# Attention scores in two halves of 64 key columns: a two-layer graph network on TensorE

## The chip, the core and the metric

The kernel runs on one core of one Trainium2 chip. A core has TensorE (matrix products), VectorE (DVE), ScalarE (ACT), GpSimd (POOL) and SyncE (SP), each with its own queue of instructions, and 16 DMA engines. The metric is the time of one launch in microseconds (us) on the device, as a median over runs. "The span" is the time from the first to the last instruction of one profiled execution.

## What is computed

For 8 graphs of 1024 nodes with 128 features, the kernel applies two pre-normed residual layers. The first takes the maximum over up to 25 neighbours of each node and a linear layer. The second is a masked transformer layer, and its attention is what matters here:

```python
allowed = (adj > 0) | (jnp.swapaxes(adj, 1, 2) > 0) | eye
qkv = x @ Wqkv.T + bqkv            # 8 heads of 16 features
scores = jnp.einsum('bhqd,bhkd->bhqk', q * scale, k)
scores = jnp.where(allowed[:, None], scores, -jnp.inf)
attn = jax.nn.softmax(scores, axis=-1)
ctx = jnp.einsum('bhqk,bhkd->bhqd', attn, v)
```

After it come the output projection, a norm, a feed-forward layer of 512 hidden columns and a second norm.

## The kernel before

Semaphores and a table of steps written by hand set the order. A loop over stages s from -3 to 8 has 32 steps n each (L1815, L1817). In a stage the attention of graph s runs, while its neighbours in the pipeline are worked on beside it: projections and linear layers of graph s + 1, neighbour lists and pooling of graphs s + 2 and s + 3, output projection and feed-forward of the earlier halves. The tables at the top of the file say at which step each piece stands. There are 8 graphs times 32 steps, 256 attention steps.

A step takes one tile of 128 keys, one half of 512 queries and one group of 4 heads. Each engine runs its own copy of the loop. On TensorE a step has three parts:

- `scores` (L1658 and on). For each head `a` of the four, the product of a 32-row strip of keys, `k[part, :]`, 128 key columns, with the same 32 rows of 512 queries goes to bank `a` of the PSUM tensor `sc` (L1673). A head has 16 features, and a strip has two heads' rows, of which the keys of the other head are zeroed. Keys are the weights that are loaded into the array, queries are streamed. The operands are f32. These products use tiles of 32 rows by 128 columns of the array, at four row positions. Then 16 products of 32 rows by 32 columns in bf16 add the mask, `barred`, to each quarter of each bank (L1677). The last mask of heads 1 and of heads 3 raises `s_scores`.
- `contexts` (L1681 and on). The products of the previous step's probabilities with the values of each head, in f32, 128 rows by 17 weight columns, go to four column positions of the PSUM tensor `cb` (L1693).
- whatever the tables put at this step: mask counts (L1602 to L1607), transposes (L1579, L1722, L1765), projections (L1731, L1800 to L1810), feed-forward (L1749, L1757).

ScalarE does two exponentials a step (L1469), each over two banks of `sc`, 128 by 1024 elements, into `probs`. There is one set of four banks, so the scores of step i wait until both exponentials of step i - 1 are done, and the exponentials wait for the scores and masks of their own step. The contexts of step i - 1 stand on TensorE behind the scores of step i. `wide_scores` (L1622) is a branch taken when the scores may be large; it isn't touched.

In the profile an f32 product has two records of a weight load (LDWEIGHTS, on the row "PEld") and two of a product (MATMUL, on "PE"), one pair for each of two passes; a bf16 product has one pair.

## Time and profile before

| | us |
|---|---|
| median of 3 runs | 1479.81 |
| lowest, highest run | 1477.68, 1483.33 |
| span of the profiled execution | 1257.3 |
| median less span | 222.5 |
| TensorE busy in the span | 1051.1 |
| ScalarE busy | 805.9 |
| VectorE busy | 809.0 |
| GpSimd busy | 737.5 |

The profile gives the span of the execution it was taken from; a total time of that execution isn't listed beside it. What lies around the span is taken here from the median of the runs. Busy time of TensorE counts a record from its start to a modelled end, and products overlap, so how long a group of products takes is read from starts and from the chain of work that ended last. [...] Times in the timeline are from the start of the span.

### The profile page before, as it was taken

The numbers are of one execution on the slowest core, as the hardware profiler recorded it, in microseconds if no ns is written. First come the engines' busy times: TensorE is split into PE (matmuls) and PEld (weight loads), VectorE is DVE, ScalarE is ACT, GpSimd is POOL, SyncE is SP. The second block draws the span as 40 slices with busy tenths as digits, with TensorE's granted clock in tenths as the row PEclk, the third lists the DMA queues.
The fourth block names the chain that finished last, engine by engine and source line by source line (L and its number), as shares of the span: only waits on it lengthen the run. The fifth ranks groups of instructions, "written<-read, shape, count | busy, mean of one in ns | idle before, by whom it ended". The sixth has DMA issues, their size and how long they took to land.

```text
span 1257.3 us, 29309 instructions
## 1 busy us (share of the span) xinstructions
PE 1051.1 (84%) x10998; PEld 407.3 (32%) x10998; DVE 809.0 (64%) x3062; ACT 805.9 (64%) x1031; POOL 737.5 (59%) x741
## 2 busy tenths in 40 slices
PE   0136687688993989999999999999999999999874
PEld 0122331243331433343434333434343334333222
DVE  7866887758778476977797869776364534122323
ACT  1221257677852767788878887888768756875541
POOL 4776677567777777777777777777777520000000
PEclk9556789899997899999999999999999999999996
DMA  6523336416322534353435343532242210000000
GB/s 188 167 69 105 93 103 158 147 53 137 119 83 80 140 85 135 104 121 85 131 112 115 87 129 107 120 86 62 78 69 71 55 52 18 18 3 10 10 9 8
DMA packets 95157, 110.77 MB, mean 88 GB/s; under 512 B 17081, under 2 KB 75969, under 8 KB 94977
## 3 DMA queue, kind: packets, MB, share of 16 engines
q1 hardware_dynamic: 68352, 62.67, 16.4%
q0 software_dynamic: 22816, 44.61, 15.6%
q8 instruction: 101, 1.65, 0.5%
q10 hardware_dynamic: 3808, 1.19, 0.4%
q14 instruction: 80, 0.65, 0.2%
HBM read 91.10 MB, written 12.85 MB: 83 GB/s over the span
## 4 chain that ended last, share of the span: by engine, by line
PE 63%; ACT 11%; DVE 9%; POOL 7%; issue 6%; DMA 3%; DVEq 0%; POOLq 0%; ACTq 0%; SPq 0%
PE sc L1673 20%; PE cb L1693 13%; ACT probs L1469 10%; PE sc L1677 7%; PE m L1749 5%; PE m L1757 4%; POOL nb_low L716 3%; POOL nb_low L694 3%; PE m L1579 2%; PE m L1602 2%; PE sc L1715 1%; DMA nb_low<-h_rows,lsorted 1%; PE m L1731 1%; PE m L1607 1%; PE m L1779 1%
## 5 line engine op out<-in xcount | busy, mean ns | idle before, releaser
L1469 ACT ACTIVATE probs<-sc 128x1024 f32<-128x1024 f32 x512 | 496.5, 1022 | 247.6 <-PE sc L1677 245.6
L694 POOL DMA_INDIRECT nb_low<-h_rows,lsorted x474 | 470.1, 992 | 172.3 <-issue 126.1
L1693 PE MATMUL cb<-probs,va 128*17 128x512 f32 x2048 | 272.3, 604 | 4.8 <-issue 4.1
L1673 PE MATMUL sc<-q_near,k_g 32*128 32x512 f32 x1024 | 147.8, 644 | 21.7 <-ACT probs L1469 18.5
L1673 PE MATMUL sc<-q_far,k_g 32*128 32x512 f32 x1024 | 149.6, 654 | 16.3 <-ACT probs L1469 15.9
L1016 DVE TENSOR_REDUCE agg<-nb_low 128x128 f32<-128x1024 f32 (+10 forms) x58 | 96.4, 1662 | 54.3 <-DMA nb_low<-h_rows,lsorted 31.5
L1677 PE MATMUL sc<-barred,negident 32*32 32x512 bf16 x4096 | 112.9, 388 | 0.3 <-issue 0.2
L830 DVE MAX8 cand<-keys 128x8 f16<-128x128 f16 x512 | 105.4, 279 | 2.2
L716 POOL DMA_INDIRECT nb_low<-h_rows,first_lists x80 | 80.1, 1001 | 42.5 <-issue 23.2
L1677 PEld LDWEIGHTS sc<-barred,negident 32*32 32x32 bf16 x4096 | 35.4, 88 | 198.6 <-issue 198.6
L1461 ACT ACTIVATE barred<-m 128x512 bf16<-128x512 f32 x128 | 73.4, 610 | 40.6 <-PE m L1607 40.6
L1480 ACT ACTIVATE m<-keys 128x1024 fp8e5<-128x1024 f16 x64 | 67.2, 1059 | 38.8 <-DVE keys L826 38.8
L826 DVE SCALAR_TENSOR_TENSOR keys<-adj_t,prio 128x1024 f16<-128x1024 int32 x64 | 80.2, 1253 | 10.4 <-DVEq L1023 6.6
L674 POOL DMA_INDIRECT pooled_rows<-agg,lsorted x56 | 61.3, 1094 | 26.5 <-issue 14.3
L1749 PE MATMUL m<-turned,w1T 128*128 128x512 f32 x128 | 65.3, 634 | 1.0 <-ACT turned L1453 1.0
L667 POOL DMA_INDIRECT neighbour_lists<-lst,rank_i x48 | 49.1, 1024 | 28.1 <-DVE rank_i L910 14.7
L1673 PEld LDWEIGHTS sc<-q_near,k_g 32*128 32x128 f32 x1024 | 40.6, 184 | 71.2 <-ACT probs L1469 44.2
L1757 PE MATMUL m<-wide_tiles,w2T 128*128 128x512 f32 x128 | 63.2, 618 | 0.0
L1673 PEld LDWEIGHTS sc<-q_far,k_g 32*128 32x128 f32 x1024 | 40.8, 186 | 64.3 <-ACT probs L1469 44.0
L694 POOL DMA_INDIRECT nb_high<-h_rows,lsorted x46 | 47.0, 1021 | 14.0 <-issue 12.5
L1693 PEld LDWEIGHTS cb<-probs,va 128*17 128x17 f32 x2048 | 34.1, 95 | 63.7 <-issue 63.0
L1493 ACT ACTIVATE wide_tiles<-m,b1c 128x512 f32<-128x512 f32 x64 | 44.0, 687 | 15.3 <-PE m L1749 13.8
(182 smaller groups left out, 1457.6 us busy)
## 6 DMA issues: line engine op xcount, KB each, us to landing
adj_t<-in_adj_dram SPq DMA_DIRECT2D x64, 512.0 KB
nb_low<-h_rows,lsorted POOLq DMA_INDIRECT x474
xh<-in_x_dram SPq DMA_DIRECT2D x8, 512.0 KB
h_rows<-xh SPq DMA_DIRECT2D x8, 512.0 KB
hl<-h_rows SPq DMA_DIRECT2D x8, 512.0 KB
x<-in_x_dram SPq DMA_DIRECT2D x16, 256.0 KB
out_dram<-h2T SPq DMA_DIRECT2D x16, 256.0 KB
ag<-pooled_rows SPq DMA_DIRECT2D x7, 512.0 KB
```

The source lines that it names most:

```text
L694: pool.indirect_dma_start(out=dst, out_offset=None, in_=h_rows[0:(f + 1) * (N + 1), :], in_offset=bass.IndirectOffsetOnAxis(ap=lsorted[:, ...
L716: pool.indirect_dma_start(out=first_slots(t)[:, k, :], out_offset=None, in_=h_rows[0:(f + 1) * (N + 1), :], in_offset=bass.IndirectOffsetO ...
L826: nc.vector.scalar_tensor_tensor(out=keys[:, t, :], in0=adj_t[:, t % 2, :], scalar=0.0, in1=prio[:, :], op0=ALU.not_equal, op1=ALU.mult).t ...
L830: ch.step(nc.vector.max(cand[:, t, 8 * c:8 * c + 8], keys[:, t, c * CW:(c + 1) * CW]))
L1016: ch.link(nc.vector.tensor_reduce(a, first.rearrange("p k c -> p c k"), AX.X, ALU.max))
L1461: nc.scalar.activation(barred[:, kt, half * HALF:(half + 1) * HALF], m[:, bank, :], ACT.Relu, bias=1.0, scale=-1.0).then_inc(done, 1)
L1469: nc.scalar.activation(probs[:, i % 2, 2 * pair:2 * pair + 2, :], sc[:, 2 * pair:2 * pair + 2, :], ACT.Exp, scale=SCALE).then_inc(s_probs, 1)
L1673: nc.tensor.matmul(sc[:, a, :], k[part, :], q[part, :], start=True, stop=False)
L1677: last = nc.tensor.matmul(sc[c * SPAN:(c + 1) * SPAN, a, :], negident[b, b], barred[b, kt, qh * HALF:(qh + 1) * HALF], start=False, stop=True)
L1693: last = nc.tensor.matmul(cb[a * SPAN:a * SPAN + VW, :], va[:, u % 2, a, kt, :], probs[:, i % 2, a, :], start=(kt == 0), stop=(kt == T - 1))
L1749: nc.tensor.matmul(m[:, bank, :], w1T[:, k * P:(k + 1) * P], turned[:, half * HALF:(half + 1) * HALF], start=True, stop=True).then_inc(s_h ...
L1757: last = nc.tensor.matmul(m[:, half, :], w2T[:, k, :], hid[:, k, :], start=(k == 0), stop=(k == FC - 1))
```

## The change

```diff
--- before.py
+++ after.py
@@ -1670,7 +1670,9 @@
                     k, q = keys_of(hg, g, kt), queries_of(hg, g, qh)
                     for a in range(GROUP):
                         part = slice(a * SPAN, (a + 1) * SPAN)
-                        nc.tensor.matmul(sc[:, a, :], k[part, :], q[part, :], start=True, stop=False)
+                        for c in range(2):
+                            cols = slice(2 * c * SPAN, 2 * (c + 1) * SPAN)
+                            nc.tensor.matmul(sc[cols, a, :], k[part, cols], q[part, :], start=True, stop=False)
                     for a in range(GROUP):
                         for c in range(GROUP):
                             b = slice((c + a) % GROUP * SPAN, ((c + a) % GROUP + 1) * SPAN)
```

Each score product is now two: the first has key columns 0 to 63 and writes partitions 0 to 63 of the bank, the second has columns 64 to 127 and writes partitions 64 to 127. Both stream the same 512 queries. The array is used in tiles of 32 rows by 64 columns, at four row and two column positions. The masks, the contexts, all waits and the other engines stay as they were; lines after L1673 move by two.

On TensorE, in two steps in a row without other work (`sc` the scores' banks, `k_g` the keys, `barred` and `negident` the mask and its identity, `cb` the contexts), there stood before:

```order
264 L1673 MATMUL sc<-q_near,k_g 128x512 [waits probs]
265 L1673 MATMUL sc<-q_near,k_g 128x512 x3
266 L1677 MATMUL sc<-barred,negident 32x512 x16
267 L1693 MATMUL cb<-probs,va 17x512 [waits probs]
268 L1693 MATMUL cb<-probs,va 17x512 x3
269 L1673 MATMUL sc<-q_near,k_g 128x512 [waits probs]
270 L1673 MATMUL sc<-q_near,k_g 128x512 x3
```

and now:

```order
264 L1675 MATMUL sc<-q_near,k_g 64x512 [waits probs]
265 L1675 MATMUL sc<-q_near,k_g 64x512 x7
266 L1679 MATMUL sc<-barred,negident 32x512 x16
267 L1695 MATMUL cb<-probs,va 17x512 [waits probs]
268 L1695 MATMUL cb<-probs,va 17x512 x3
269 L1675 MATMUL sc<-q_near,k_g 64x512 [waits probs]
270 L1675 MATMUL sc<-q_near,k_g 64x512 x7
```

Eight products of 64 columns stand in the place of four of 128, the wait stays on the first of them, and nothing else moved.

## Rows read from the trace of the kernel before

**Rows 1.** the page: busy time and instructions by engine, then busy tenths in 40 slices

```profile
PE 1051.1 (84%) x10998; PEld 407.3 (32%) x10998; DVE 809.0 (64%) x3062; ACT 805.9 (64%) x1031; POOL 737.5 (59%) x741
...
PE   0136687688993989999999999999999999999874
```

**Rows 2.** the chain that ended last, by line: whole span, 160 to 460 us, 460 to 1218 us

```profile
by line: PE sc L1673 19.8%; PE cb L1693 12.6%; ACT probs L1469 10.0%; PE sc L1677 6.7%; issue 5.7%; PE m L1749 4.7%; PE m L1757 4.4%; POOL nb_low L716 3.1%; POOL nb_low L694 2.7%; PE m L1579 2.3%; PE m L1602 1.6%; PE sc L1715 1.4%; DMA nb_l
...
by line: PE sc L1673 15.0%; ACT probs L1469 13.8%; issue 10.2%; POOL nb_low L694 7.8%; PE cb L1693 5.4%; PE sc L1677 5.1%; DMA nb_low<-h_rows,lsorted 4.2%; DVE cand L830 3.1%; POOL neighbour_lists L667 2.5%; DVE keys L826 2.4%; DVE agg L101
...
by line: PE sc L1673 26.9%; PE cb L1693 18.8%; ACT probs L1469 11.0%; PE sc L1677 9.2%; PE m L1757 6.6%; PE m L1749 6.4%; PE m L1579 3.1%; PE m L1602 2.3%; PE m L1607 1.8%; issue 1.7%; PE m L1731 1.6%; PE m L1722 1.3%; PE m L1791 1.3%; PE m
```

**Rows 3.** the chain in order of time, a steady step: start us, us, what

```profile
625.29 1.07 PE sc L1673 x8
626.37 0.37 PE sc L1677 x16
626.73 0.98 PE cb L1693 x8
...
630.02 1.07 PE sc L1673 x8
```

**Rows 4.** timeline of a step without other work: start us, us, engine, line, operation [idle before]

```profile
208.10 1.14 PE L1673 MATMUL sc<-q_near,k_g 32*128 32x512 f32 x8 [1.05 <-ACT probs L1469]
...
211.64 0.71 PE L1673 MATMUL sc<-q_near,k_g 32*128 32x512 f32 x4 [1.05 <-ACT probs L1469]
...
206.11 1.94 ACT L1469 ACTIVATE probs<-sc 128x1024 f32<-128x1024 f32 x2 [1.60 <-PE sc L1677]
```

**Rows 5.** records of one step, duration in ns min/median/max

```profile
L1673 PEld LDWEIGHTS sc<-q_near,k_g x8: 181/182/184, 625.2 to 625.4; 32*128 32x128 f32 x8
L1673 PE MATMUL sc<-q_near,k_g x8: 587/640/692, 625.2 to 625.8; 32*128 32x512 f32 x8
...
L1693 PE MATMUL cb<-probs,va x8: 592/598/604, 626.7 to 627.1; 128*17 128x512 f32 x8
```

**Rows 6.** timeline, narrow windows, parts of the same step

```profile
625.22 0.20 PEld L1673 LDWEIGHTS sc<-q_near,k_g 32*128 32x128 f32 x4 [0.76 <-ACT probs L1469]
...
625.76 0.61 PE L1673 MATMUL sc<-q_near,k_g 32*128 32x512 f32 x4
...
626.29 0.14 PEld L1677 LDWEIGHTS sc<-barred,negident 32*32 32x32 bf16 x16 [0.76 <-issue]
626.30 0.43 PE L1677 MATMUL sc<-barred,negident 32*32 32x512 bf16 x16
...
626.66 0.62 PE L1693 MATMUL cb<-probs,va 128*17 128x512 f32 x4
...
627.10 0.61 PE L1693 MATMUL cb<-probs,va 128*17 128x512 f32 x4
```

**Rows 7.** timeline, contexts and the projection in the same tile shape

```profile
696.28 0.61 PE L1693 MATMUL cb<-probs,va 128*17 128x512 f32 x4
696.71 0.59 PE L1808 MATMUL m<-h2T,wqk 128*32 128x512 f32 x4
```

**Rows 8.** records of the masks in one step; rank counts on the timeline

```profile
L1677 PE MATMUL sc<-barred,negident x16: 385/385/385, 626.3 to 626.3; 32*32 32x512 bf16 x16
...
173.36 0.18 PE L1617 MATMUL m<-abovesum,onesb 128*128 128x26 bf16 x1
173.39 0.17 PE L1620 MATMUL m<-onehot,before 128*128 128x26 bf16 x1
```

**Rows 9.** instruction fetches on the page; a score stage with a pause

```profile
q8 instruction: 101, 1.65, 0.5%
...
964.43 0.30 PEld L1673 LDWEIGHTS sc<-q_near,k_g 32*128 32x128 f32 x4 [0.24 <-ACT probs L1469]
...
965.27 0.30 PEld L1673 LDWEIGHTS sc<-q_near,k_g 32*128 32x128 f32 x4 [0.54 <-issue]
```

**Rows 10.** records of a score stage at the half clock

```profile
L1673 PE MATMUL sc<-q_far,k_g x8: 1052/1135/1218, 244.2 to 245.2; 32*128 32x512 f32 x8
```

## The prediction

> **What bounds the kernel now.** I read the page's busy times and slices first, then the chain of work that ended last, then single steps, in order of time and record by record. TensorE is busy for 84% of the span, and stands at 9 tenths from the 16th of the 40 slices (about 470 us) to the 37th, where ScalarE and VectorE have 64% over the span [rows 1]. The chain says the same: over the whole span 19.8% lies in the score products of L1673, between 160 and 460 us 15.0% of that stretch, between 460 and 1218 us 26.9% [rows 2]. There are 256 steps, each with four score products, eight records of two passes [rows 3].
>
> In a steady step the chain runs through TensorE alone: 1.07 us scores, 0.37 us masks, 0.98 us contexts, then other work (here 2.31 us) until the next step [rows 3]. In a step without other work the chain is a ring, scores, masks, two exponentials on ScalarE (1.94 us), and the next scores start 0.05 us after them: 3.54 us from 208.10 to 211.64 [rows 4]. The scores' time lies on the path in both kinds. It doesn't where TensorE waits for something outside the ring (an adjacency list, pooled rows, the DVE), which is most of the first 160 us and part of the 300 us after that. That is the difference between 15.0% and 26.9%.
>
> **What a score stage consists of.** The two passes of a product show as 692 and 587 ns; the two of a context product, which has 17 weight columns in place of 128, as 604 and 592 ns [rows 5]. The first pass is longer by the weight load that nothing hides, as the start of each stage waits until TensorE has emptied: 105 ns for 128 columns, 12 ns for 17. The second pass's weights are loaded beside the first pass. The same is seen in the starts: 625.23 to 625.76, 0.53 us, for scores, 626.66 to 627.10, 0.44 us, for contexts, against 0.43 us between products that follow each other with loads hidden, 696.28 to 696.71 [rows 6, 7]. The four tiles don't start at once: four loads of 181 ns take 0.20 us together, so the fourth starts 20 ns after the first, 6.7 ns apart [rows 6]. And from the second pass's start to the masks' first load it is 0.53 us (625.76 to 626.29): 0.43 of streaming, 0.02 of these starts, and some 0.09 in which the array empties before the tile shape changes. Where the shape doesn't change, that gap isn't there: those two starts are contexts and a projection behind them, both in tiles of 128 rows by 32 columns [rows 7]. [...] So: 105 + 427 + 427 + 20 + 90 = 1069 ns, against 1.07 on the chain.
>
> **The change, part by part.** (1) Weight load. 64 columns in place of 128: between 12 ns for 17 and 105 ns for 128 the straight line gives 12 + 93 x 47/111 = 51 ns. Gain 54 ns a step. Its bounds are 0 (the two tiles of a row group load one after the other, 51 + 51) and 54.
>
> (2) Starts. Eight tiles in place of four. Four more at 6.7 ns are 27 ns, if tiles of two columns start like the four of scores and of contexts, which span 20 ns each (0.20 us against 181 ns, 0.62 us against 604 ns) [rows 5, 6]. Bounds: 16 masks take 0.43 us at 385 ns each, so 3 ns apart and 12 ns in all [rows 6, 8]; the small products of the rank counts start 25 to 30 ns apart [rows 8], which would make it 100 to 110 ns. I take 27, since f32 products with two records each are the nearest.
>
> (3) Streaming. The queries now go through each row group twice, at the same time. That it costs nothing rests on two rows: the contexts have four column tiles that all use the same 128 rows, in f32, and their four first passes lie within 20 ns of each other; the masks have 16 tiles, four to a row group, and are all 385 ns [rows 6, 8]. Neither is four row groups by two column groups in f32; I take 0, and keep the loss as a rival.
>
> (4) Tile shape changes. Three a step before and after (scores, masks, contexts), so the 90 ns of emptying stays. This is why I don't expect more than the load.
>
> (5) What waits on it. ScalarE's exponential waits for the last mask of each pair, which starts 27 ns earlier; no wait, no DMA and no instruction of another engine moves. The 1.02 us of an exponential stays.
>
> (6) Instructions. 1024 more products are 2048 more pairs of load and matmul, beside 10998 [rows 1]. The fetches stand at 101 packets; I found one score stage that was broken off by a pause, at 964.43, its second half starting 0.84 us later [rows 9]. With 19% more instructions of TensorE that is 0.2 us more in all; the upper bound, a pause for each of some 16 more packets, is 13 us. I take 0.
>
> The sum is 54 - 27 = 27 ns a step. On the path: 19.8% of 1257.3 us is 249 us, over 1.07 us 232 stages. 232 x 27 ns = 6.3 us. [...] The profiled span of 1257.3 us becomes 1251.0. The median of the runs is 222.5 us above that span; nothing of it is seen in the trace and I leave it alone: 1479.8 - 6.3 = 1473.5 us.
>
> [...]
>
> **The rivals.** *Row groups in turn (slower).* If the second tile of a row group can't be loaded while the first streams, each pass happens twice in a row: two more streams of 427 ns, 0.85 us a step, in steady steps and in the ring alike, 232 x 0.85 = 197 us, 1677 us. It decides as soon as the second tile's first load comes over 0.4 us after the first's. Against it stand the contexts [rows 6]; for it, that no row shows this shape. [...] 4%.
>
> *Loads in turn (no change).* Streams go together, but the two loads of a row group follow each other: the load costs 102 ns as before, with up to 27 ns more of starts: 0 to 6.3 us slower, 1479.8 to 1486.1. Against it: contexts' second passes follow their first by 0.44 us for all four tiles, which leaves room for one load of 12 ns, not four [rows 5, 6]. 13%.
>
> *The starts cost nothing (more gain).* If the eight starts fit in the time of four, 54 ns a step remain: 232 x 54 ns = 12.5 us, 1467.3 us. For it: the masks' 3 ns. 14%.
>
> *TensorE's gain is taken back.* The ring and steady steps both hold scores, but where a step ends on something else (the DVE, pooled rows) a gain turns into waiting; the chain's share has this in it already. If all of it went, 1479.8. 5%.
>
> That the change doesn't do what it says is as good as excluded: the order shows eight products of 64 columns for four of 128. 1% for that and what I haven't thought of on the slow side.
>
> **How the numbers follow.** The forecast, 1473.5, has 63%, with 1470 to 1477 as its own range (20 to 35 ns a step and the scatter of the runs, 1477.68 to 1483.33 around their median). The range of 8 in 10 has to take in the rivals of no change and part of those of more gain: 1466.5 to 1483. Half a percent, about what a measurement of this kernel can tell from no change, is 7.4 us, so the bound is at 1472.4 and the forecast lies just inside it. Faster by over 0.5%: the 14% of the greater gain and a quarter of the forecast's, 0.29. Slower by over 0.5%: the 4%, 1%, and something for the upper bounds of starts (110 ns would be 13 us slower) and pauses, 0.10. The same: 0.61.
>
> **What would show it.** In the changed profile a first pass of L1675 of 638 ns and a second of 587; eight loads of 130 ns with the last of the first passes some 46 ns after the first; second passes 0.48 us after the first; a stage of 1.04 us on the chain where 1.07 stands; masks and contexts as before. A first pass over 692 ns, or fewer than eight products within 60 ns, or a stage of 1.9 us, would show which rival holds. The prediction is wrong if the stage shrinks by 27 ns and the span doesn't follow, or if the time outside the span moves with the number of instructions.

## The result

| | before | changed |
|---|---|---|
| median of the runs, us | 1479.41 (4 runs) | 1492.41 (4 runs) |
| lowest, highest | 1477.68, 1483.33 | 1491.15, 1499.03 |
| changed / before, 95% interval | | 1.0093 [1.0071, 1.0116] |
| span of the profiled execution | 1257.3 | 1489.4 |

The changed kernel is 13 us slower; 1473.5 was forecast, with a range from 1466.5 to 1483. One thing has to be said of the table, or its last row can't be read: the trace of before that the prediction rests on is of an execution of 1257.3 us, while the timed runs of the same kernel take 1480. A second profile of the kernel before (c0_before below) has a span of 1480.8 us, and the changed kernel's has 1489.4 us for a run of 1491.15. So what lies outside a span is under 2 us, not 222.5, and the two profiles to be compared are c0_before and the changed kernel's.

The stage itself is what the prediction said. The chain of the changed kernel in a steady step, in order of time (start us, us, what):

```profile
1343.83 1.04 PE sc L1675 x16
1344.87 0.36 PE sc L1679 x16
1345.24 0.98 PE cb L1695 x8
...
1347.77 1.04 PE sc L1675 x16
```

and the records of one stage, durations in ns min/median/max, then the eight first passes on the timeline:

```profile
L1675 PEld LDWEIGHTS sc<-q_far,k_g x16: 127/130/131, 802.0 to 802.1; 32*64 32x64 f32 x16
L1675 PE MATMUL sc<-q_far,k_g x16: 587/613/638, 802.0 to 802.5; 32*64 32x512 f32 x16
...
801.96 0.24 PEld L1675 LDWEIGHTS sc<-q_far,k_g 32*64 32x64 f32 x16 [1.46 <-ACT probs L1469]
```

1.04 us where 1.07 stood in [rows 3], a first pass of 638 ns where 692 stood and a second of 587 as before [rows 5]. The loads end 0.24 us after the first began. Masks and contexts kept 0.36 to 0.37 and 0.98 us. Of the 256 stages of the changed kernel without indirect transfers (g2 below), 245 take 1.04 or 1.05 us; in its partner of before, 245 take 1.07. The medians are 1.048 and 1.071 us: the stage is 23 ns shorter, where 27 was forecast.

What the prediction says of loads and of the start of a stage can be read from the single records. Medians over the stages at a granted clock of 1.00 (a share of full speed), in ns:

| weight columns, run | stages | first load | first pass | second pass | first pass's start to the second loads | to the second pass |
|---|---|---|---|---|---|---|
| 128, before | 250 | 181 | 692 | 587 | 107 | 533 |
| 96, e4_before_96 | 230 | 154 | 665 | 587 | 80 | 507 |
| 64, changed | 233 | 128 | 638 | 587 | 53 | 480 |
| 17 (contexts), before | 252 | 93 | 604 | 592 | 18 | 441 |

From 128 to 96 to 64 columns the load gets shorter by 27 and 26 ns and the first pass by 27 and 27. The loads of the second pass start 107, 80, 53 and 18 ns into the first one, and the second pass is not longer for them. So the first pass carries 105, 78, 51 and 12 ns of load. A load of another tile shape never starts beside these products: in the kernel before the masks' first load comes 515 ns or more after the start of the last score product (251 steps at a granted clock of 1.00), that of the contexts 312 ns or more after the last mask (251), and that of whatever follows the contexts in another shape 520 ns or more after the last context product (237). Where the projection follows the contexts in the same shape, its load starts 1 or 2 ns after that product in 12 of 13 cases. The least wait at a change of shape follows the length of the last product: 520 ns behind 512 columns in f32, whose passes start 429 ns apart, 200 behind 128 columns in f32 (109 apart), 147 behind the mask counts (55 apart), 101 behind the rank counts of 26 columns (25 apart). So the next shape's load comes 76 to 92 ns after the last pass has streamed, whatever its length, and that is what these traces show of TensorE emptying between stages. At a granted clock of 0.50 the two passes of the kernel before last 1218 and 1052 ns [rows 10], and in 12 stages of the changed kernel 1110 and 1056.

The loss is elsewhere. First the page of the execution that was shown of before, then of c0_before, then of the changed kernel: the chain by engine, and the groups of the exponentials (busy us, mean ns | idle us before them and what ended it):

```profile
PE 63%; ACT 11%; DVE 9%; POOL 7%; issue 6%; DMA 3%; DVEq 0%; POOLq 0%; ACTq 0%; SPq 0%
...
L1469 ACT ACTIVATE probs<-sc 128x1024 f32<-128x1024 f32 x512 | 496.5, 1022 | 247.6 <-PE sc L1677 245.6
```

```profile
PE 53%; ACT 18%; another core or an unknown queue 11%; DVE 9%; issue 7%; DMA 1%; DVEq 0%; POOL 0%; ACTq 0%; POOLq 0%
...
L1469 ACT ACTIVATE probs<-sc 128x1024 f32<-128x1024 f32 x512 | 499.5, 1022 | 421.1 <-PE sc L1677 301.6
L694 POOL DMA_INDIRECT nb_low<-h_rows,lsorted x474 | 468.9, 989 | 353.3 <-PE sc L1677 138.1
```

```profile
PE 1115.1 (75%) x13046; PEld 399.6 (27%) x13046; DVE 798.9 (54%) x3062; ACT 804.4 (54%) x1031; POOL 731.9 (49%) x741
...
PE 51%; ACT 19%; another core or an unknown queue 11%; issue 10%; DVE 7%; DMA 1%; ACTq 1%; DVEq 0%; SPq 0%
...
L1469 ACT ACTIVATE probs<-sc 128x1024 f32<-128x1024 f32 x512 | 497.1, 1021 | 463.0 <-PE sc L1679 307.2
L694 POOL DMA_INDIRECT nb_low<-h_rows,lsorted x474 | 468.0, 987 | 361.9 <-PE sc L1679 163.7
```

ScalarE idles 247.6 us ahead of its exponentials in the first, 421.1 in the second and 463.0 in the third, with nearly the same busy time. TensorE is busy for 84% of the span in the first (its page is in [rows 1]) and 75% in the other two. Between the two kernels as they run, the wait of the exponentials grows by 42 us and the chain's "issue" share goes from 7 to 10%. The program has one core: "another core or an unknown queue", and "remote" in the lines below, stand where the profile finds no instruction that ended shortly before the semaphore's update.

What such a wait is shows on the timeline of two steps of the changed kernel (start us, us, engine, line [idle before <-releaser]):

```profile
749.49 1.00 POOL L674 DMA_INDIRECT pooled_rows<-agg,lsorted  x1 [0.30 <-issue]
...
749.71 0.43 PE L1679 MATMUL sc<-barred,negident 32*32 32x512 bf16 x16
...
751.45 1.94 ACT L1469 ACTIVATE probs<-sc 128x1024 f32<-128x1024 f32 x2 [1.42 <-PE sc L1679]
...
751.78 0.96 POOL L694 DMA_INDIRECT nb_low<-h_rows,lsorted  x1 [1.29 <-PE sc L1679]
...
753.04 0.94 POOL L694 DMA_INDIRECT nb_low<-h_rows,lsorted  x1 [0.30 <-issue]
...
754.29 0.95 POOL L694 DMA_INDIRECT nb_low<-h_rows,lsorted  x1 [0.30 <-issue]
754.49 0.14 PEld L1679 LDWEIGHTS sc<-barred,negident 32*32 32x32 bf16 x16 [0.81 <-issue]
754.49 0.43 PE L1679 MATMUL sc<-barred,negident 32*32 32x512 bf16 x16
...
756.27 1.02 ACT L1469 ACTIVATE probs<-sc 128x1024 f32<-128x1024 f32 x1 [2.39 <-PE sc L1679]
```

The masks end at 750.14, their exponential starts at 751.45, 1.31 us later, and the profile shows nothing else that ScalarE waited for. In the shown execution of before this took 0.05 us (the lines further down). TensorE's semaphore updates, which the trace lists apart, come at 751.43, 751.52 and 751.61 here, and at 756.25, 756.34 and 756.43 in the next step: 0.9 to 1.0 us after GpSimd's last indirect transfer of a train ended (750.49 and 755.24), and 92 ns apart. GpSimd's next three wait for the same signal, so the pattern repeats itself: the next masks end in the third transfer again. I call such a signal late, and transfers that follow each other with no more than their usual 0.3 us between them a train. In the shown execution a transfer does no such thing:

```profile
626.30 0.43 PE L1677 MATMUL sc<-barred,negident 32*32 32x512 bf16 x16
626.35 0.97 POOL L667 DMA_INDIRECT neighbour_lists<-lst,rank_i  x1 [0.30 <-issue]
...
626.78 1.94 ACT L1469 ACTIVATE probs<-sc 128x1024 f32<-128x1024 f32 x2 [0.76 <-PE sc L1677]
```

Counted over all 256 steps (late: the step's first exponential starts over 0.2 us later than the usual 0.46 us after the start of the last mask that it waits for; "in a transfer": that mask ends while an indirect transfer runs; worked out from the single records):

| | late steps | sum of lateness, us | masks that end in a transfer, late of all | median from a train's end to the signal, ns |
|---|---|---|---|---|
| before, as shown | 12 | 7.5 | 8 of 151 | 649 |
| c0_before | 160 | 209 | 113 of 126 | 879 |
| changed | 167 | 239 | 137 of 138 | 937 |

The 209 us of the second row are of the size of the 223.5 us that lie between the two executions of the same kernel, though not all of them need lie on the path. The clock adds to it: from the first score product on, TensorE is busy for 40 us at a granted clock of 0.50 in the shown execution and for 129 us in c0_before. Between the two kernels that are compared the clock makes no difference, as the changed kernel has 130 us there. And the transfers alone don't make a signal late: in the shown execution they stand in trains of up to 83, 1.25 us apart, where c0_before has trains of three for the most part, and still nothing is held up. Whatever the change does, it does to a kernel of the second kind.

The loss is not spread over the steps. By the start of graph 2 (572 us) the changed kernel is 8.3 us behind c0_before, and over the 900 us that follow only 1.2 us are added (the last row of the table below, under "Without any indirect transfer").

### The profile page after: what moved, and what is told of

Read it like the earlier page. It is cut to its first block, busy times and chain, and to the rows that moved or that the text cites. A ratio compares the mean times of both kernels' runs of the same rounds, so it can differ in the third digit from the quotient of the medians.

```text
span 1489.4 us, 33405 instructions
## 1 busy us (share of the span) xinstructions
PE 1115.1 (75%) x13046; PEld 399.6 (27%) x13046; DVE 798.9 (54%) x3062; ACT 804.4 (54%) x1031; POOL 731.9 (49%) x741
## 4 chain that ended last, share of the span: by engine, by line
PE 51%; ACT 19%; another core or an unknown queue 11%; issue 10%; DVE 7%; DMA 1%; ACTq 1%; DVEq 0%; SPq 0%
PE sc L1675 16%; ACT probs L1469 15%; PE sc L1679 12%; PE cb L1695 8%; PE m L1751 3%; PE m L1759 3%; PE m L1579 1%; PE sc L1717 1%; PE m L1602 1%; ACT barred L1461 1%; PE m L1781 1%; PE m L1782 1%; PE m L1607 1%; DVE st L767 1%
## 5 line engine op out<-in xcount | busy, mean ns | idle before, releaser
L1469 ACT ACTIVATE probs<-sc 128x1024 f32<-128x1024 f32 x512 | 497.1, 1021 | 463.0 <-PE sc L1679 307.2
L694 POOL DMA_INDIRECT nb_low<-h_rows,lsorted x474 | 468.0, 987 | 361.9 <-PE sc L1679 163.7
L1695 PE MATMUL cb<-probs,va 128*17 128x512 f32 x2048 | 302.6, 640 | 3.8 <-issue 2.5
L1675 PE MATMUL sc<-q_near,k_g 32*64 32x512 f32 x2048 | 156.8, 652 | 98.9 <-ACT probs L1469 91.8
L1675 PE MATMUL sc<-q_far,k_g 32*64 32x512 f32 x2048 | 147.9, 633 | 81.2 <-ACT probs L1469 72.0
L1679 PE MATMUL sc<-barred,negident 32*32 32x512 bf16 x4096 | 123.6, 403 | 8.0 <-issue 7.8
L1016 DVE TENSOR_REDUCE agg<-nb_low 128x128 f32<-128x1024 f32 (+10 forms) x58 | 95.5, 1646 | 57.9 <-DMA nb_low<-h_rows,lsorted 29.7
L1675 PEld LDWEIGHTS sc<-q_near,k_g 32*64 32x64 f32 x2048 | 31.8, 134 | 156.5 <-ACT probs L1469 133.5
L1032 DVE RECIPROCAL rden<-m 128x16 f32<-128x16 f32 x32 | 8.2, 256 | 122.3 <-PE m L1724 111.8
L1675 PEld LDWEIGHTS sc<-q_far,k_g 32*64 32x64 f32 x2048 | 30.8, 133 | 133.0 <-ACT probs L1469 113.3
L1602 PE MATMUL m<-m,ident 128*128 128x512 fp8e5 x128 | 53.3, 416 | 11.8 <-issue 11.4
L1695 PEld LDWEIGHTS cb<-probs,va 128*17 128x17 f32 x2048 | 37.1, 96 | 76.1 <-issue 74.9
```

The lines of the kernel that those rows point to most:

```text
L694: pool.indirect_dma_start(out=dst, out_offset=None, in_=h_rows[0:(f + 1) * (N + 1), :], in_offset=bass.IndirectOffsetOnAxis(ap=lsorted[:, ...
L1016: ch.link(nc.vector.tensor_reduce(a, first.rearrange("p k c -> p c k"), AX.X, ALU.max))
L1469: nc.scalar.activation(probs[:, i % 2, 2 * pair:2 * pair + 2, :], sc[:, 2 * pair:2 * pair + 2, :], ACT.Exp, scale=SCALE).then_inc(s_probs, 1)
L1675: nc.tensor.matmul(sc[cols, a, :], k[part, cols], q[part, :], start=True, stop=False)
L1679: last = nc.tensor.matmul(sc[c * SPAN:(c + 1) * SPAN, a, :], negident[b, b], barred[b, kt, qh * HALF:(qh + 1) * HALF], start=False, stop=True)
L1695: last = nc.tensor.matmul(cb[a * SPAN:a * SPAN + VW, :], va[:, u % 2, a, kt, :], probs[:, i % 2, a, :], start=(kt == 0), stop=(kt == T - 1))
```

## The experiments

All comparisons are with runs of the kernel before on the same chip.

**The two kernels again.** c0_before is the kernel before, c1_after the changed one, no edit.

> The kernel before, unchanged, as a control. The profile shown for it has a span of 1257.3 us, yet its runs take 1479 us, while the changed kernel's profile has a span of 1489.4 us beside runs of 1492. Theory A (two modes): the kernel before has in most of its executions the same late signals as the changed kernel, the first exponential starting 1.6 to 1.8 us after the masks where 0.46 us is normal, in over a hundred of 256 steps; its profile here then has a span of 1470 to 1480 us. Rival (the change brings the late signals): the span is 1257 us again, with late signals in under ten steps. The time is 1479 in both.

> The changed kernel, unchanged, as a second look. Theory A: the count of steps with a late signal varies between executions, 1490 us in all. Rival (late signals are bound to the place in the program): the same steps are late as in the first profile.

Measured: c0_before 1482.33 us against 1478.38 of the same code beside it, ratio 1.0029 [1.0002, 1.0055]: two groups of runs of one kernel can differ by 0.3% and their interval doesn't say so. From one group of experiments to the next the kernel before differs by more: 1478.38 and 1483.12 on one chip, 1478.69, 1481.35 and 1467.92 on another. So among kernels of some 1480 us a difference under 5 us means little even beside each other, and one under 15 us means little between groups; the runs without transfers, below, scatter far less. What the change costs is taken from pairs that ran beside each other. c1_after 1487.5 (a single run), span 1485.8, with the late signals in the same steps as in the first profile (165 of 256, 232 us).

**Order of the two halves.** Does it matter that both column tiles of a row group follow each other?

```diff
-for a in range(GROUP):
-    part = slice(a * SPAN, (a + 1) * SPAN)
-    for c in range(2):
+for c in range(2):
+    for a in range(GROUP):
+        part = slice(a * SPAN, (a + 1) * SPAN)
```

> The eight score products are written with the column half outside and the head inside, so that neighbours in the queue have different row groups. If the slowdown comes from two tiles of one row group one behind the other, this gains 5 us or more on the changed kernel, 1480 to 1487 us. If it comes from the number of products or of instructions, it stays at 1492.

1489.34, ratio 1.0082 [1.0045, 1.0119]. The order is worth nothing that can be told apart here. With the records of the stage above, which show no load and no product waiting for another, the rivals of row groups or loads in turn are out.

**Without gathers.** GpSimd writes one column with a memset where it gathered, so the pooled rows are not the kernel's; scatters of lists and sends of pooled rows stay.

```diff
-pool.indirect_dma_start(out=dst, out_offset=None, in_=h_rows[...], ...).then_inc(landed, 16)
+pool.memset(dst[:, 0:1], 0.0).then_inc(landed, 16)
```

> The kernel before without its neighbour gathers: the 554 indirect transfers of L694 and L716 on GpSimd are replaced by one-column memsets behind the same waits, so the neighbours' maximum isn't computed and the output differs. Theory (TensorE's signals arrive late while GpSimd is in an indirect transfer; 209 us of it in the kernel before): fewer than 40 steps have a late signal and the time falls to 1230 to 1290 us. Rival (late signals come from elsewhere, such as profiling or instruction fetch): over 100 steps stay late and the time stays above 1430 us.

> The changed kernel with the same gathers left out (the neighbours' maximum isn't computed). Theory: without late signals only the shorter score stage is left, 27 ns in some 232 steps, so it is 4 to 7 us faster than the kernel before without gathers. Rival (the eight products themselves cost more than they save): it is 8 us or more slower than that kernel, as with gathers.

1242.1 and 1250.57, ratios 0.8383 and 0.8434. The first falls in what was expected; the second came out as the rival had it. Taking the gathers out takes 240 us away and nearly all late signals (23 and 28 steps are left), which fits a hold-up by the gathers. But the changed kernel is still 8.5 us the slower one. Step by step its trace gains 0.024 us in nearly every step on its partner, and loses 1.4, 2.3, 3.8 and 2.0 us at steps 10 to 12 of graphs 2 to 5, where the eight scatters of the neighbour lists run one behind the other, and 3.1 us at two steps late in graph 0. One such place on the timeline of e3, graph 4:

```profile
735.18 0.43 PE L1679 MATMUL sc<-barred,negident 32*32 32x512 bf16 x16
735.55 1.05 PE L1695 MATMUL cb<-probs,va 128*17 128x512 f32 x8
735.59 0.96 POOL L669 DMA_INDIRECT neighbour_lists<-lst,rank_i  x1 [0.30 <-issue]
...
738.71 1.02 ACT L1469 ACTIVATE probs<-sc 128x1024 f32<-128x1024 f32 x1 [3.77 <-remote]
...
740.64 0.96 POOL L669 DMA_INDIRECT neighbour_lists<-lst,rank_i  x1 [0.30 <-issue]
...
742.71 2.01 PE L1675 MATMUL sc<-q_near,k_g 32*64 32x512 f32 x16 [3.81 <-issue]
```

The masks end at 735.6 and ScalarE hears of it at 738.7. In the partner, e2, the same masks' signal got through between two transfers after 0.6 us, at 730.97 for masks from 729.91 on, and the second one at 733.16. So a train doesn't stop the signals altogether; they trickle. The last line holds a second cost: after TensorE had stood idle for 3.8 us its score stage takes 2.01 us where 1.04 is usual, at a granted clock of 0.50. Busy us of each engine, granted clock, DMA share and GB/s of that stretch, in e3 and then in e2:

```profile
742.70:746.00 3.30, 3.29 (x36) 0.63 (x40) 2.73 (x18) 1.91 (x3) 1.59 (x5) 0.50 0.00 0
```

```profile
734.00:741.00 7.00, 6.22 (x40) 1.89 (x44) 3.96 (x25) 3.71 (x6) 4.19 (x7) 1.00 0.04 9
```

**Without any indirect transfer.** The scatters, sends and reads of what they wrote are replaced by copies and small memsets on GpSimd as well (lists unsorted, pooled rows read from the rows that were to be gathered, so other values are computed).

```diff
-pool.indirect_dma_start(out=lists[k][:, :], out_offset=..., in_=lst[:, t, :], ...).then_inc(s_lists_out, 16)
+pool.tensor_copy(out=lsorted[:, k, t, :], in_=lst[:, t, :]).then_inc(s_lists_out, 16)
-pool.indirect_dma_start(out=pooled[k][:, :], out_offset=..., in_=agg[:, t % AGGS, :], ...).then_inc(...)
+pool.memset(spare[:, f * T + t:f * T + t + 1], 0.0).then_inc(...)
```

> The kernel before without any indirect transfer on GpSimd: besides the gathers, the scatters of the lists become copies in SBUF, the scattered store of the pooled rows is left out and their load reads other rows (the first layer's aggregate and the order of the lists are not computed). Theory: the late signals that the kernel without gathers still had at the scatters are gone too, under 12 steps late, 1215 to 1240 us. Rival: steps 10 to 12 of each graph still stall.

> The changed kernel without any indirect transfer on GpSimd, the same parts left out. Theory (the score stage is 27 ns shorter in every step and the loss arises only where signals are held up): 4 to 7 us faster than the kernel before with the same left out. Rival (the eight products cost in themselves): 3 us or more slower than it.

Their pages, g1 and then g2:

```profile
PE 1053.4 (83%) x10998; PEld 406.8 (32%) x10998; DVE 867.2 (69%) x3120; ACT 806.4 (64%) x1031; POOL 121.1 (10%) x1018
...
L1469 ACT ACTIVATE probs<-sc 128x1024 f32<-128x1024 f32 x512 | 496.6, 1023 | 262.3 <-PE sc L1677 260.2
```

```profile
q8 instruction: 117, 1.92, 0.6%
...
L1469 ACT ACTIVATE probs<-sc 128x1024 f32<-128x1024 f32 x512 | 496.6, 1022 | 259.4 <-PE sc L1679 257.5
```

1267.14 (4 runs, 1266.11 to 1267.93) and 1264.43 (1263.4 to 1265.05). The first is above the 1215 to 1240 that were expected and above e2's 1242, and that wasn't looked into; VectorE is busy for 867 us in it where it has 795 in e2. Here the changed kernel is the faster one, by 2.7 us, and their runs don't overlap. That is less than the 4 to 7 expected: the traces show the step by step gain of 0.024 us, 6.1 us over 256 steps, and half of it given back at single steps, 1.4, 1.5 and 1.1 us about step 18 of graphs 2, 3 and 4, around which the chain runs through VectorE's pooling (L992, L1016) and not TensorE. Scatters and sends together, then, turn 2.7 us of gain into 8.5 us of loss.

Start of the changed kernel's step less the start of its partner's, us, at the first step of each graph and at the last step of all ("end"), from the traces:

```
graph                        1      2      3      4      5      6      7    end
no indirect transfer     -2.25  -2.97  -2.19  -1.24  -0.77  -1.19  -2.02  -2.77
no gathers                2.24   2.26   2.85   4.46   8.60   9.91   9.36   8.60
all (changed, c0_before)  3.31   8.34   9.63   9.61   9.78  10.26  10.27   9.52
```

**A longer train.** The release of the gathers is taken out of the kernel before except for a tile's first one, so trains of up to 20 take the place of trains of three.

```diff
-return 2 * (STEPS * max(f - AHEAD, 0) + min(first + (k - least(f) + ahead) // a_step, last))
+return 2 * (STEPS * max(f - AHEAD, 0) + first)
```

> The kernel before with the gathers of a tile no longer spread three to a step: each waits only for the step of its tile's first, so they run one behind the other, 1.25 us apart. If a signal waits for the end of the whole train of transfers, it comes several us late in few steps; if only for the transfer in flight, about 1 us late in about as many steps as before. Total work of GpSimd is the same. Time between 1440 us (fewer steps held up) and 1560 us (longer hold-ups); I expect 1510.

1813.46, ratio 1.2271 [1.2174, 1.2368], far beyond what was expected. Part of it is the clock: the granted clock of its runs is 0.82 in the mean, that of the kernel before beside them 0.93. Its page and a stretch of its timeline:

```profile
L1469 ACT ACTIVATE probs<-sc 128x1024 f32<-128x1024 f32 x512 | 502.3, 1023 | 664.3 <-remote 354.1
```

```profile
901.02 0.42 PE L1677 MATMUL sc<-barred,negident 32*32 32x512 bf16 x12
901.04 0.94 POOL L694 DMA_INDIRECT nb_low<-h_rows,lsorted  x1 [0.30 <-issue]
901.73 0.40 PE L1677 MATMUL sc<-barred,negident 32*32 32x512 bf16 x2 [0.29 <-issue]
902.29 0.95 POOL L694 DMA_INDIRECT nb_low<-h_rows,lsorted  x1 [0.31 <-issue]
902.49 0.37 PE L1677 MATMUL sc<-barred,negident 32*32 32x512 bf16 x1 [0.35 <-issue]
903.22 0.59 PE L1677 MATMUL sc<-barred,negident 32*32 32x512 bf16 x1 [0.36 <-issue]
```

This shows a second effect. Not only the signals are late: TensorE itself stops in the middle of its masks and goes on with one or two at a time, one pause to each transfer. The same is in the two kernels that are compared. c0_before, then the changed kernel, at the eight scatters of graph 1:

```profile
318.70 0.50 PE L1677 MATMUL sc<-barred,negident 32*32 32x512 bf16 x16
319.13 0.60 PE L1693 MATMUL cb<-probs,va 128*17 128x512 f32 x1
...
320.25 0.62 PE L1693 MATMUL cb<-probs,va 128*17 128x512 f32 x2 [0.52 <-issue]
321.03 0.97 POOL L667 DMA_INDIRECT neighbour_lists<-lst,rank_i  x1 [0.30 <-issue]
321.67 0.62 PE L1693 MATMUL cb<-probs,va 128*17 128x512 f32 x2 [0.80 <-issue]
...
326.12 1.02 ACT L1469 ACTIVATE probs<-sc 128x1024 f32<-128x1024 f32 x1 [0.96 <-remote]
```

```profile
321.31 0.44 PE L1679 MATMUL sc<-barred,negident 32*32 32x512 bf16 x4
...
322.79 0.62 PE L1679 MATMUL sc<-barred,negident 32*32 32x512 bf16 x2 [1.04 <-issue]
...
324.25 0.63 PE L1679 MATMUL sc<-barred,negident 32*32 32x512 bf16 x2 [0.84 <-issue]
...
325.67 2.08 PE L1679 MATMUL sc<-barred,negident 32*32 32x512 bf16 x8 [0.79 <-issue]
327.64 1.02 ACT L1469 ACTIVATE probs<-sc 128x1024 f32<-128x1024 f32 x1
```

In both, TensorE gets through some 100 records after the train's start (114 in the first, 105 in the second) and then goes at the pace of the transfers. Before, all 16 masks were out by then and the pauses fell in the contexts, which nobody waits for. Now the scores have 32 records in place of 16 and the pauses fall in the masks, on which the exponentials wait. The next exponential starts 1.5 us later than in c0_before; 1.1 us of it the kernel was behind already, so the pauses in the masks cost 0.4 us here and not the 2 us that they last. In c0_before the masks' signal was held up until 326 us as well, though they were out by 319.2. The number of records is alike at other places (of the 24 pauses over 0.35 us after 200 us in the changed kernel 22 come 76 to 157 records after their train's start, seven at the rank counts after 88 to 92), but it isn't a constant: the other two come after 28 and 48. Pauses make 23.1 us in c0_before and 23.7 us in the changed kernel, against 0.2 us in the shown execution of before and 0.4 and 1.6 us in g1 and g2. Their sum is the same; what differs is where they lie: nine of these in the masks of the changed kernel (three in its second profile, c1_after) where c0_before has one. But that isn't the account of the loss, as other traces show: e4 and f3 below have five pauses of over 0.35 us in their masks and are no slower than the kernel before (see the table behind the next experiments).

**Number of products or their shape?** f1 keeps score products of 128 columns and cuts eight of the sixteen masks into two of 256 columns: eight more products of another kind. f2 and f4 leave the masks of heads 0 and 2 out of the kernel before and of the changed one: eight fewer, so two heads of four have no mask.

```diff
-last = nc.tensor.matmul(sc[..., a, :], negident[b, b], barred[b, kt, qh * HALF:(qh + 1) * HALF], start=False, stop=True)
+cuts = (0, HALF // 2, HALF) if a < 2 else (0, HALF)
+for lo, hi in zip(cuts, cuts[1:]):
+    last = nc.tensor.matmul(sc[..., a, lo:hi], negident[b, b], barred[b, kt, qh * HALF + lo:qh * HALF + hi], ...)
```

> The kernel before with the masks of heads 0 and 1 cut into two products of 256 query columns each: 8 more bf16 products a step, 16 more records as in the changed kernel, no other tile shape, no more streaming. Theory 2 (TensorE's records cost where signals are held up by GpSimd's indirect transfers, whatever the records are): some 13 to 25 us slower than the kernel before, and a late signal arrives some 50 ns later after the end of the indirect transfer, 930 ns where the control has 879. Rival (the 64-column tiles are at fault): 0 to 6 us slower (the masks' starts), 879 ns.

> The kernel before without the masks of heads 0 and 2: 8 products, 16 records a step fewer; the masks of those heads are left out of the result. The mask stage starts out some 26 ns shorter. Theory 2: 6 us from the stage and 13 to 20 us from fewer records, so 19 to 26 us faster than the kernel before. Rival: 4 to 8 us faster.

> The changed kernel without the masks of heads 0 and 2 (left out of the result): as many records a step as the kernel before, with the score stage of the changed kernel. Theory 2: the changed kernel is 13 us slower at 16 more records, so here it returns to the kernel before less the shorter stages, 1465 to 1473 us, and 13 to 20 us above the kernel before with the same masks left out less 6 us. Rival (tile shape): 1484 to 1488 us.

| | records a step | us | ratio to before, 95% |
|---|---|---|---|
| f2_before_8masks | 48 | 1481.04 | 1.0005 [0.9970, 1.0040] |
| before | 64 | | 1 |
| f4_after_8masks | 64 | 1479.27 | 0.9989 [0.9960, 1.0018] |
| changed | 80 | 1492.41 | 1.0093 [1.0071, 1.0116] |
| f1_masks_split | 80 | 1497.15 | 1.0116 [1.0057, 1.0174] |

(Records of scores, masks and contexts in a step, a load and its product being two.) f1 has the old score products and loses as much as the changed kernel, and the changed kernel without eight masks loses nothing. So it goes with the number of products in a step, not with the tiles of 64 columns; f3 below, which has such tiles and no more products, is not slower either. (The row of the changed kernel is from the first group of runs, against the kernel before of that group.) f1's own cost in the stage, 0.03 us a step in the masks, is at most 8 us (256 x 0.03) of its 18, which is what was expected of it. f2 and f4 came out as neither theory had it. The number isn't a price by itself: from 48 to 64 nothing is gained or lost. The two kernels with 48 and 64 records are no clean test of that, though, as f2's runs have a mean granted clock of 0.905 where the runs of before beside them have 0.923, and its profile has TensorE busy for 166 us at a granted clock of 0.50. Where between 64 and 80 the cost sets in, and whether it is a step or a slope, the runs don't say. What rises with the products in all of these runs is the number of instruction fetches too: 101 packets in the kernel before and in f4, 117 in the changed kernel and in f1.

**What is a shorter stage worth?** e4 and f3 compute 96 and 64 of the 128 key columns with one product each (the remaining scores are masks alone), so the stage shrinks with no product added. e5 adds one product of 16 columns to the changed kernel, four records, whose waits lengthen the stage to 1.11 us.

```diff
-nc.tensor.matmul(sc[:, a, :], k[part, :], q[part, :], start=True, stop=False)
+nc.tensor.matmul(sc[0:96, a, :], k[part, 0:96], q[part, :], start=True, stop=False)
```

> The kernel before, four score products a step in tiles of 32 rows by 128 columns, but with the first 96 key columns only: the scores of keys 96 to 127 of each tile are left out and the last quarter's mask starts its own sum. The stage becomes as short as in the changed kernel, 1.04 us, with four products. Theory (the loss comes from where the masks' end falls in GpSimd's gathers): 6 to 13 us slower than the kernel before, late signals sum to 225 us or more. Rival (the loss comes from eight products or from the tile shape): 3 to 7 us faster than the kernel before, late signals sum to 209 us as there.

> Four score products a step of the first 64 key columns alone, in the tiles of the changed kernel (32 rows by 64 columns); the scores of keys 64 to 127 of each tile are left out and their masks start their own sums. Records as before. The stage should be 1.02 us, 54 ns shorter. Theory 2: 10 to 15 us faster than the kernel before (54 ns in 232 steps is 12.5). Rival (the tile shape costs): no faster, or slower.

> The changed kernel with one more small product a step (16 query columns, overwritten at once), which makes the score stage 30 to 90 ns longer. Theory: late signals sum to less than in the changed kernel, and the time is 1475 to 1490 us, no slower than the changed kernel in spite of more work. Rival (the number of products costs): 1495 to 1510 us.

e4: 1476.94, 0.9965 [0.9942, 0.9987]. f3: stage 1.02, 1474.83, 0.9975 [0.9948, 1.0002]. e5: 1509.65, 1.0171 [1.0133, 1.0209]. In e4 and e5 it was the rival that came true, and f3 gained less than expected. A stage of 27 ns less brought 5 us and one of 53 ns less 4 us, where 232 stages would give 6.3 and 12.3. The first agrees with 6.3, as its interval reaches from 2 to 9 us; only f3 falls short. The likely reason, not shown by a run of its own, is the late signal: its time is set by the end of the train, so where it is late, masks that end 53 ns sooner wait 53 ns longer. The sums of lateness go that way, 209 us in c0_before, 210 in e4, 217 in f3. By the ratios e5 is 11.5 us slower than the changed kernel; its 65 ns in the steps that aren't late are some 6 us of that, and the rest wasn't separated.

Put side by side, the profiled executions, one of each and with a scatter of several us, show that none of these counts gives the time:

| | records a step | span, us | late steps' sum, us | pauses over 0.35 us in the masks, after 200 us | TensorE busy at a granted clock of 0.50, us |
|---|---|---|---|---|---|
| f2_before_8masks | 48 | 1489.2 | 197 | 8 | 166 |
| c0_before | 64 | 1480.8 | 209 | 1 | 129 |
| e4_before_96 | 64 | 1469.5 | 210 | 5 | 114 |
| f3_before_64 | 64 | 1469.5 | 217 | 5 | 113 |
| f4_after_8masks | 64 | 1481.8 | 233 | 2 | 150 |
| changed | 80 | 1489.4 | 239 | 9 | 130 |
| c1_after | 80 | 1485.8 | 232 | 3 | 126 |
| f1_masks_split | 80 | 1499.4 | 240 | 4 | 121 |
| e5_after_pad | 84 | 1509.4 | 223 | 7 | 123 |

f4 has the lateness of the changed kernel and the time of the kernel before; e5 has less lateness than the changed kernel and takes 20 us more.

**Where the loss falls.** If the trains of eight scatters made most of it, breaking them up or leaving them out should bring the two kernels together. h1 and h2 are the kernel before and the changed one with the scatters released two steps later; h3 and h4 copy the lists, unsorted, with no scatter. Unsorted lists make every tile gather more (L694 795 times in place of 520), so h3 and h4 are for comparison with each other alone.

```diff
-SCATTER_LATE = 40
+SCATTER_LATE = 42
```

> The kernel before, with one number changed: the eight scatters of the neighbour lists (L667) of graphs 4 and on are released from step 42 of their count on, three a step, in place of 40. Before, the ranks come so late that five of the eight are released at once and the eight form one train of 10 us. If the hold-up of TensorE's signals in such trains is what costs, the train falls apart into pieces of three and each of four graphs saves 1 to 3 us: 1470 to 1478, against 1479 to 1483 for the kernel before. If the length of a train doesn't matter, 1479 to 1485. If the lists come too late for the gathers behind them, 1485 or more.

> The changed kernel with the same number changed. If most of the changed kernel's loss is made in the scatters' trains, where its 16 more records a step meet the hold-up, it falls by more than the kernel before does: 1473 to 1483, within 5 us of the kernel before with the same change. If the loss is made at the gathers of three a step, it stays 8 to 13 us above that kernel: 1483 to 1492.

> The kernel before without the indirect scatters of the neighbour lists (L667) and the load of them (L660): GpSimd copies the lists unsorted into the same buffer. Gathers and the sends of pooled rows stay, with wrong rows. If the gathers alone hold up signals: 1440 to 1475.

> The changed kernel without the same scatters. With gathers and scatters left out the changed kernel was 2.7 us faster than its partner, with gathers alone left out 8.5 us slower, so the scatters' trains would make 11 us of difference: then this kernel is within 3 us of h3_before_noscatter. If the gathers make their own part of the loss, it is 5 to 12 us slower than h3_before_noscatter.

The kernel before took 1467.92 beside them. h1 1480.82, 1.0073 [1.0039, 1.0108]; h2 1491.3, 1.0151 [1.0107, 1.0196]; h3 1877.42; h4 1887.11. Later scatters make the kernel slower, if anything (by 13 us against the runs beside it, by nothing against those of the other groups), and the changed kernel stays 10.5 us behind. Without scatters it is 9.7 us behind. h1's and h3's times fall outside what their first theories had, h3's because of the added gathers. My last theory, that the scatters' trains make most of it, falls: against the 2.7 us of gain without any transfer, scatters and sends make 11 us of difference, gathers and sends 12, and all together 16, which is not the sum.

## Why the prediction was wrong

*Steps (1), (2), (3) and (4), the stage, were right* within 4 ns (23 ns less, not 27): the load's gain of 54 ns (692 to 638), eight tiles started in 51 ns (801.962 to 802.013) where 46 was given for them, no cost of streaming the queries twice at once (a second pass is 587 ns as before), the same gap ahead of the masks (their first load 515 to 517 ns after the last second pass's start in both kernels). Four row groups by two column groups do run together: sixteen loads, two products to each row group, are all done in 0.24 us while first passes of 638 ns are under way.

No run shows the 427 ns of streaming that the sum of the stage has twice. In their place the runs show 429 ns between products that follow each other with loads hidden (696.281 to 696.710), and 428 to 429 from first to second pass once the load's share is taken off (533 less 105, 507 less 78, 480 less 51, 441 less 12).

*Path.* 232 stages on the path came from the shares of the shown execution [rows 2]. In the timed executions some 160 of 256 steps end in a late signal, and there a shorter stage should be worth nothing. Where no indirect transfer is left the stage's gain is on the path in nearly every step, and still only 2.7 of 6.1 us come out at the end; the steps that give the rest back are those where the chain runs through VectorE's pooling. With the transfers, e4's 27 ns brought 5 us (2 to 9) and f3's 53 ns brought 4 (0 to 8). So some of the 6.3 us may be missing, but this term is not what made 13 us of loss.

*Base: "The median of the runs is 222.5 us above that span; nothing of it is seen in the trace and I leave it alone".* This is the step that failed first. The 222.5 us are not outside the span: a run takes under 2 us more than its span. They are inside the span of each timed run, which has 160 late steps (209 us), pauses and three times the work at a granted clock of 0.50 that the shown execution had (129 us, 40), and the change costs only where indirect transfers of GpSimd are left. The term was left at nothing, and measured as the difference between a gain of 2.7 us without indirect transfers and a loss of 13 us with them.

*Step (5), "no wait, no DMA and no instruction of another engine moves".* True, and not enough: waits were not added, but the time that a signal takes is not a constant. From a train's end to the signal 879 ns became 937, and over 160 late steps 58 ns would be 9 us, if all of them were on the path. That they are is not shown, and two things speak against it: f4 has a lateness of 233 us and loses nothing, and of the 9.5 us that the changed kernel is behind c0_before 8.3 are there before graph 2 begins, while the late steps go on to graph 6.

*Step (6), "I take 0", bounds 0 and 13 us.* The size of the upper bound was right by accident, the mechanism wrong. The fetches went from 101 to 117 packets, 16 more as estimated, but in g2 as well, where nothing was lost. So fetches alone cost nothing. Whether they do beside indirect transfers isn't separated from the number of products, as both rise together in every run.

*The rivals.* The slower rival, row groups in turn, was another mechanism and is excluded. None of them named a cost that depends on what GpSimd does at the same time. The prediction's own last sentence named this outcome ("if the stage shrinks by 27 ns and the span doesn't follow"), but gave it no price.

*What is shown and what is not.* Shown: the stage is 23 ns shorter; without indirect transfers the change is a gain of 2.7 us, with them a loss of 8.5 to 13; eight more products of another kind lose as much or more; tiles of 64 columns cost nothing by themselves; signals are late and TensorE pauses in trains of transfers. Not shown: by which way the products cost. That pauses move from the contexts into the masks is seen in one window, where it cost 0.4 us; c1_after has only three such pauses and is still 5 us longer in its span than c0_before, and e4 and f3 have five without a loss. The longer delay of each late signal doesn't order the runs either. Open: why the shown execution of before had no late signals, though 151 of its masks ended in a transfer; where between 64 and 80 records the cost sets in; and what holds the signals up. One rival touches all of it. Each run beside the experiments has its own span, so it was recorded, and the hold-up may come from the recording of so many small instructions; whether it is there without a recording wasn't tried. No version beat the kernel before: those that were as fast or faster leave part of the work out.

## What to carry to other kernels

Before a span is used, hold it against the runs' times: a profile that is 15% short of them is of an execution of another kind, and the difference may be the very thing that the change acts on. Where GpSimd issues indirect transfers beside TensorE, count the small products as well as their time, and look for the wait between the last product and its consumer: 0.05 us or 1.3 us tells which case it is. A stage made shorter by more, smaller products can lose there: here it was 23 ns shorter and the kernel went from 1479.41 to 1492.41 us. When a wait ends late, look at the granted clock behind it as well: here a wait of 3.8 us was followed by a stage at a granted clock of 0.50, 2.01 us long.

## What the chip showed that was not expected

- During a train of indirect transfers on GpSimd (0.94 us each, 1.25 us apart) TensorE's signals come late: 137 of 138 masks that ended in a transfer, by 1.4 us in the mean over 167 late steps (239 us); the held signals come from about 0.94 us after the train on, 92 ns apart. In one execution of the kernel before this did not happen (8 of 151), though its trains had up to 83 transfers.
- In a longer train TensorE stops, mostly after about 100 records of loads and products (76 to 157 in 22 of 24 cases), and goes on with one or two at a time, one pause of 0.3 to 1.0 us to each transfer; with unpaced gathers the kernel went from 1481.35 to 1813.46 us.
- Two column tiles of 64 in each of four row groups stream and load together in f32: eight first passes of 638 ns, sixteen loads in 0.24 us.
